# Softmax normalisation of every second half sequence moved from GpSimd to VectorE in a fused transformer layer

## The chip, the cores and the metric

The kernel runs on one core of a Trainium2 chip. The metric is the time of one execution on the device in microseconds, as the median of several runs. A profiled execution leaves a trace, and a page that sums it up. In the trace PE is TensorE's matrix multiply, PEld its weight load, DVE is VectorE, ACT is ScalarE, POOL is GpSimd, and SP is the queue that issues the DMAs.

## What is computed

One transformer layer on `x` (128 sequences, 128 tokens, 256 features) with a context of the same shape: self-attention, cross-attention, and a gated feed-forward block. Attention has 16 heads of 16 features. Queries, keys, values and the softmax weights are rounded to 8 bits.

```
h1 = ln(x);  x = attn(h1, h1) + x
h2 = ln(x);  x = attn(h2, context) + x
h3 = ln(x);  a, g = split(h3 @ w1 + b1);  x = (a * gelu(g)) @ w2 + b2 + x

attn:  sim  = fq(q) @ fq(k).T * SCALE          # per head, 128 x 128
       attn = softmax(sim)
       out  = (fq(attn, dw) @ fq(v)) @ wo + bo
```

`fq(attn, dw)` divides the softmax weight by the step `dw` and rounds it to 0..255. In the kernel the division by the row sum, the division by `dw` and the rounding are one instruction that writes an 8-bit number: that is what the text calls normalising.

## The kernel before

Four sequences make a group, and there are 32 groups. The program is a pipeline over groups: one **pass** of 16 **steps** does the first attention of one group (steps 0 to 7) and the second attention of the group before (steps 8 to 15). Each step is one half of a sequence: 8 heads, and `t % 2` says which half and which of two buffers `r` it uses. Between these lie the pass's matrix products, listed by step in `JOBS`: transposes of the three layer norms (`ctxT`, `ln1T`, `ln2T`, `ln3T`), the q, k and v products, the output products `wo1` and `wo2`, and the feed-forward products `gate`, `up` and `down`. Passes 3 to 30 are a hardware loop; those before and after are written out. Each engine has its order fixed in its `body`, and semaphores join them.

The chain of step t, with the names that the texts use:

- **scores(t)** on TensorE (L533) write `S`. It waits until exps(t-2) have read the same buffer.
- **max(t)** on VectorE (`row_max`, L747) and **shift(t)** (`max_shift`, L754): the negated row maximum, then its scaled form.
- **exps(t)** on ScalarE (L597): 8 activations of 128 columns into `ex`. Those of a half head group for which `ACT_SUMS` asks it also give the row sum; each such activation is followed by an accumulator read. exps(t) wait for shift(t), and for norm(t-2), which reads the same buffer of `ex`.
- **row sum(t)** on VectorE (L771) for the heads that ScalarE did not sum, and **inv(t)** (`sum_inverse`, L779), the reciprocal.
- **norm(t)** on GpSimd (`normalise`, L952): 8 instructions, one a head, from `ex` and `inv_total` into the low bytes of `pn`.
- **turn(t)**: SP issues a transposing DMA from `pn` to `pt`, and **pv(t)** on TensorE (L549) reads `pt`.

VectorE's order in step t is: row sum and inv of step t-1 (with the output products of the step before between them), max(t+1), the transposes' second halves (`hq_lo`, `hf_lo`, L804), shift(t+1), the casts of q and k (`qb` L791, `km` L793 and L794), other jobs, and in steps 0, 3 and 4 the statistics of a layer norm (L875, L880). GpSimd does norm(t-1) in step t, then in steps 1, 4 and 5 the four small instructions of a layer norm's scale (`ln_rstd`, L963 to L968), and in steps 4, 12 and 15 one addition of a bias row over 128x1024 (`with_bias`, L971: into `xb2`, `xb3`, `xr`). ScalarE applies the layer norms (`ln_norm`, L632) in steps 2, 5 and 6. TensorE does in step t (t even) scores(t+1), the first jobs, scores(t+2), the rest of the jobs and pv(t-2); at an odd t the jobs and pv(t-2).

Where a step number runs past 15, scores(0) and the like belong to the next pass.

Of the kernel before, what the change touches and what calls it, by code (L numbers as in the profile page):

```python
# [27 lines left out]
I8, U8, U16, I32 = mybir.dt.int8, mybir.dt.uint8, mybir.dt.uint16, mybir.dt.int32  # L28
ALU = mybir.AluOpType
# [3 lines left out]
P = 128  # L33
# [9 lines left out]
SCALE = DH ** -0.5  # L43
STEPS = 16
LOOP = 10
ACT_SUMS = (2, 2, 2, 2, 1, 1, 1, 0, 1, 1, 1, 0, 1, 1, 1, 2)


JOBS = [
# [105 lines left out]
def build(nc, a, out):  # L155
    ctx = ExitStack()
    with ctx:
# [3 lines left out]
        def sem(name):  # L161
            return ctx.enter_context(nc.semaphore(name))
# [68 lines left out]
        emptied = [sem(f"emptied{b}") for b in range(NL)]  # L231
        scores_done = sem("scores_done"); pv_done = sem("pv_done")
        max_done = sem("max_done"); shift_done = sem("shift_done"); exp_done = sem("exp_done")
        total_done = sem("total_done"); inv_done = sem("inv_done"); norm_done = sem("norm_done")
        pt_in = [sem(f"pt_in{r}") for r in range(2)]; o_done = sem("o_done")
        hi_done = {k: sem(f"{k}_hi") for k in ("ctxT", "ln1T", "ln2T", "ln3T")}
        bn_done = [sem(f"bn_done{s}") for s in (1, 2, 3)]
# [22 lines left out]
        def wait(eng, s, value):  # L260

            if not isinstance(value, int) or value > 0:
                eng.wait_ge(s, value)
# [72 lines left out]
        def _(sp):  # L336
# [31 lines left out]
            def turn(it, t):  # L368
                n, r = it.duo(t), t % 2

                sp.wait_ge(norm_done, n + 1)
                sp.sem_inc(sp_waited, 1)
                wait(sp, pv_done, n - 1)
                sp.sem_inc(sp_waited, 1)
                sp.dma_start_transpose(pt[:, r, :, :], pn[:, r, :].bitcast(F16)).then_inc(pt_in[r], 16)
# [206 lines left out]
        def _(act):  # L582
# [5 lines left out]
            def exps(it, t, q):  # L588

                n, r, att = it.duo(t), t % 2, t // 8  # L590
                if q == 0:
                    act.wait_ge(shift_done, n + 1)

                    wait(act, norm_done, n - 1)
                for h in range(4 * q, 4 * q + 4):
                    kw = {"accum_out": total[:, r, h:h + 1]} if q >= 2 - ACT_SUMS[t] else {}
                    last = act.activation(ex[:, r, h * P:(h + 1) * P], S[:, 2 * r + q, (h % 4) * P:(h % 4 + 1) * P],  # L597
                                          ACT.Exp, bias=shift[:, r, h:h + 1], scale=scale_reg[att], **kw)
                last.then_inc(exp_done, 1)
# [67 lines left out]
        def _(dve):  # L667
# [105 lines left out]
            def sum_inverse(it, t):  # L773
                n, r = it.duo(t), t % 2
                if ACT_SUMS[t] < 2:
                    dve.wait_ge(total_done, total_count(it, t))

                wait(dve, norm_done, n - 1)
                dve.reciprocal(inv_total[:, r, :], total[:, r, :]).then_inc(inv_done, 1)  # L779

            def cast(it, kind, arg):

# [120 lines left out]
            def body(it):  # L903
                for t in range(STEPS):
                    b1, t1 = it.back(t - 1)
                    if b1.has_duo(t1):
                        row_sum(b1, t1)
                    for j in b1.step_jobs(t1):
                        if late(b1, t1, *j):
                            job(b1, *j)  # L910
                    if b1.has_duo(t1):
                        sum_inverse(b1, t1)

                    f, ft = it.ahead(t + 1)
                    if f.has_duo(ft):
                        row_max(f, ft)
                    jobs = [j for j in it.step_jobs(t) if not late(it, t, *j)]
                    turns = 2 if jobs and jobs[0][0].endswith("T") else 0
                    if t % 2 and jobs and jobs[0][0] == "wo1":
                        turns = 1  # L920
                    for j in jobs[:turns]:
                        job(it, *j)
                    if f.has_duo(ft):
                        max_shift(f, ft)
                    for kind, arg in b1.step_jobs(t1):
                        if kind in ("q1", "k1", "q2", "k2"):
                            cast(b1, kind, arg)
                    for j in jobs[turns:]:
                        job(it, *j)
                    layer_norms(it, t)  # L930
# [5 lines left out]
        def _(pool):  # L936
# [6 lines left out]
            def normalise(it, t):  # L943

                n, r, att = it.duo(t), t % 2, t // 8
                pool.wait_ge(inv_done, n + 1)

                wait(pool, pt_in[r], unit(it, t) * 16)
                pool.sem_inc(pool_waited, 1)
                low = pn[:, r, :].bitcast(U8).rearrange("p (h k b) -> p h k b", k=P, b=2)  # L950
                for h in range(8):
                    last = pool.tensor_scalar(low[:, h, :, 0], ex[:, r, h * P:(h + 1) * P],  # L952
                                              inv_total[:, r, h:h + 1], inv_delta[:, 4 * att + 3:4 * att + 4],
                                              ALU.mult, ALU.mult)
                last.then_inc(norm_done, 1)

            def ln_rstd(it, st, g):

# [15 lines left out]
            def body(it):  # L974
                i = it.i
                for t in range(STEPS):
                    b1, t1 = it.back(t - 1)
                    if b1.has_duo(t1):
                        normalise(b1, t1)
                    if t == 1 and it.has(-1):  # L980
                        ln_rstd(it, 1, i - 1)
# [42 lines left out]
```

## Time and profile before

| | |
|---|---|
| median of 3 runs | 3039.15 us (3035.19 to 3050.45) |
| the profiled execution | 3049.39 us, of it span 3047.6 us |
| mean granted TensorE clock | 0.96 of full |
| busy share of the span | PE 86%, POOL 74%, ACT 72%, DVE 69%, PEld 65% |
| matmul instructions | 16476 |
| instructions on DVE, ACT, POOL | 4384, 8062, 4582 |

The share of an engine is an average over the program. Matmuls are pipelined, so a busy PE is not PE at its peak. "Idle before" an instruction is put down to the engine whose semaphore came last.

### The profile page before, as it was taken

The numbers are of one execution on the slowest core, as the hardware profiler recorded it, in microseconds if no ns is written. First come the engines' busy times: TensorE is split into PE (matmuls) and PEld (weight loads), VectorE is DVE, ScalarE is ACT, GpSimd is POOL, SyncE is SP. The second block draws the span as 40 slices with busy tenths as digits, with TensorE's granted clock in tenths as the row PEclk, the third lists the DMA queues.
The fourth block names the chain that finished last, engine by engine and source line by source line (L and its number), as shares of the span: only waits on it lengthen the run. The fifth ranks groups of instructions, "written<-read, shape, count | busy, mean of one in ns | idle before, by whom it ended". The sixth has DMA issues, their size and how long they took to land.

```text
span 3047.6 us, 65749 instructions
## 1 busy us (share of the span) xinstructions
PE 2627.2 (86%) x16476; PEld 1967.5 (65%) x16476; DVE 2104.5 (69%) x4384; ACT 2195.6 (72%) x8062; POOL 2250.0 (74%) x4582
## 2 busy tenths in 40 slices
PE   2567988898988998888899888888988888898888
PEld 2345666666666666666666666666666666666666
DVE  3477777777777777777777777777777777777652
ACT  0467777777777777877777787777778777777752
POOL 0478787777878777787877778787777878777741
PEclk9778999999999999999999999999999999999999
DMA  3233233333333333333333333333333333333311
GB/s 88 49 67 67 63 78 73 72 67 76 70 66 73 77 70 70 76 70 67 73 77 70 70 76 70 66 73 77 70 69 74 69 70 70 77 70 69 63 35 28
DMA packets 617875, 209.88 MB, mean 69 GB/s; under 512 B 548304, under 2 KB 617296, under 8 KB 617296
## 3 DMA queue, kind: packets, MB, share of 16 engines
q1 hardware_dynamic: 617552, 207.06, 32.1%
q14 instruction: 301, 2.47, 0.3%
q8 instruction: 22, 0.36, 0.1%
HBM read 55.99 MB, written 16.78 MB: 24 GB/s over the span
## 4 chain that ended last, share of the span: by engine, by line
PE 40%; ACT 15%; POOL 14%; issue 12%; DVE 10%; DMA 7%; DVEq 1%; SPq 1%; POOLq 0%; ACTq 0%
PE L L452 18%; PE L L473 13%; POOL pn L952 12%; ACT ex L597 9%; DMA pt<-pn 7%; PE L L444 4%; ACT L597 3%; PE S L533 2%; DVE negmax L747 2%; PE O L549 2%; ACT h L632 2%; DVE bn L875 1%; DVE total L771 1%; POOL rstd L966 1%; ACT hq_hi L612 1%
## 5 line engine op out<-in xcount | busy, mean ns | idle before, releaser
L952 POOL TENSOR_SCALAR pn<-ex,inv_total,inv_delta 128x128 uint8<-128x128 f32 x4096 | 1858.8, 476 | 598.4 <-DVE inv_total L779 584.4
L597 ACT ACTIVATE ex<-S,shift 128x128 f32<-128x128 f32 x4096 | 1309.7, 397 | 399.6 <-POOL pn L952 388.3
L747 DVE TENSOR_REDUCE negmax<-S 128x8 f32<-128x1024 f32 x512 | 616.4, 1204 | 260.7 <-PE S L533 255.8
L597 ACT ACTIVATION_READ_ACCUMULATOR ex<-S,shift 128x1 f32 x2432 | 567.3, 233 | 0.0
L473 PE MATMUL L<-w,y 128*128 128x256 f32 x2048 | 491.3, 395 | 3.4 <-DVE xb L849 1.7
L473 PEld LDWEIGHTS L<-w,y 128*128 128x128 f32 x2048 | 404.7, 202 | 61.9 <-DVE xb L849 3.1
L452 PE MATMUL L<-hf_hi,w_hi 128*128 128x512 f32 x1024 | 434.5, 424 | 0.8 <-DVE y L844 0.8
L452 PE MATMUL L<-hf_lo,w_hi 128*128 128x512 f32 x1024 | 405.9, 396 | 0.0
L452 PE MATMUL L<-hf_hi,w_lo 128*128 128x512 f32 x1024 | 404.7, 395 | 0.0
L533 PE MATMUL S<-km,qb 32*128 32x256 bf16 x2048 | 210.1, 283 | 164.9 <-ACT ex L597 143.2
L549 PE MATMUL O<-pt,vp 128*32 128x128 f16 x4096 | 217.0, 227 | 133.4 <-DMA pt<-pn 129.7
L771 DVE TENSOR_REDUCE total<-ex 128x4 f32<-128x512 f32 (+1 forms) x352 | 272.3, 773 | 70.5 <-ACT ex L597 70.5
L549 PEld LDWEIGHTS O<-pt,vp 128*32 128x32 bf16 x4096 | 124.9, 97 | 296.0 <-DMA pt<-pn 166.9
L473 PE MATMUL L<-wo,o 128*128 128x256 f32 x1024 | 286.2, 403 | 0.6 <-ACT o L604 0.6
L844 DVE SCALAR_TENSOR_TENSOR y<-L,ff_bias,gelu 128x512 f32<-128x512 f32 x256 | 185.6, 743 | 87.7 <-PE L L452 87.3
L533 PEld LDWEIGHTS S<-km,qb 32*128 32x128 bf16 x2048 | 59.6, 93 | 281.5 <-ACT ex L597 205.5
L622 ACT ACTIVATE q<-L,qk_bias 128x512 int8<-128x512 f32 x192 | 132.0, 714 | 150.5 <-PE L L452 150.5
L452 PEld LDWEIGHTS L<-hf_hi,w_hi 128*128 128x128 f32 x1024 | 193.2, 189 | 62.6 <-issue 20.3
L625 ACT ACTIVATE gelu<-L,ff_bias 128x512 f32<-128x512 f32 x256 | 169.9, 687 | 87.8 <-PE L L452 87.1
L452 PEld LDWEIGHTS L<-hf_hi,w_lo 128*128 128x128 f32 x1024 | 192.9, 188 | 47.4
L452 PEld LDWEIGHTS L<-hf_lo,w_hi 128*128 128x128 f32 x1024 | 193.5, 189 | 40.3
L473 PEld LDWEIGHTS L<-wo,o 128*128 128x128 f32 x1024 | 184.3, 194 | 38.8 <-issue 8.2
(98 smaller groups left out, 4231.3 us busy)
## 6 DMA issues: line engine op xcount, KB each, us to landing
xin<-in_x SPq DMA_DIRECT2D x32, 512.0 KB, 3.8
xr<-in_x SPq DMA_DIRECT2D x32, 512.0 KB, 3.8
xin<-in_ctx SPq DMA_DIRECT2D x32, 512.0 KB, 3.9
out<-xb SPq DMA_DIRECT2D x64, 256.0 KB, 2.2
pt<-pn SPq DMA_TRANSPOSE x512, 3.1
ex<-in_ff_w SPq DMA_DIRECT2D x2, 1024.0 KB
w<-in_ff_w SPq DMA_DIRECT2D x1, 1024.0 KB, 7.4
ex<-in_a_wq SPq DMA_DIRECT2D x2, 256.0 KB
```

Source lines behind the costliest of these rows:

```text
L444: last = pe.transpose(L[it.bank(kind, c)][:, s * P:(s + 1) * P], src[:, s, c * P:(c + 1) * P], ident_f[:, :])
L452: last = pe.matmul(dst, w(x, c), h(y, c), start=n == 0, stop=n == 3 * blocks - 1)
L473: last = pe.matmul(dst, h(c), w(c), start=c == 0, stop=c == blocks - 1)
L533: last = pe.matmul(S[:, p, c * 256:(c + 1) * 256].rearrange("p (h k) -> p h k", h=2), qb[att][rows, c, s * P:(s + 1) * P], km[att][rows, c ...
L549: last = pe.matmul(O[32 * p:32 * p + 32, c * P:(c + 1) * P], vp[att][:, s, par, 4 * c + p, :], pt[:, r, 4 * q + 2 * c + par, :], start=par ...
L597: last = act.activation(ex[:, r, h * P:(h + 1) * P], S[:, 2 * r + q, (h % 4) * P:(h % 4 + 1) * P], ACT.Exp, bias=shift[:, r, h:h + 1], sca ...
L622: act.activation(q8[:, st, k % 2, :], L[bank][:, :], ACT.Identity, bias=bias).then_inc(emptied[bank], 1)
L625: act.activation(gelu[:, arg % 4, :], L[bank][:, :], ACT.Gelu, bias=ff_bias[:, FB + arg:FB + arg + 1]).then_inc(emptied[bank], 1)
L747: dve.tensor_reduce(negmax[:, r, :], heads(S[:, 2 * r:2 * r + 2, :].rearrange("p a n -> p (a n)")), AX.X, ALU.max, negate=True).then_inc(m ...
L771: dve.tensor_reduce(total[:, r, 0:m], heads(ex[:, r, 0:m * P]), AX.X, ALU.add).then_inc(total_done, 1)
L844: dve.scalar_tensor_tensor(out=y[:, arg, :], in0=L[bank][:, :], scalar=ff_bias[:, arg:arg + 1], in1=gelu[:, arg % 4, :], op0=ALU.add, op1= ...
L952: last = pool.tensor_scalar(low[:, h, :, 0], ex[:, r, h * P:(h + 1) * P], inv_total[:, r, h:h + 1], inv_delta[:, 4 * att + 3:4 * att + 4], ...
```

## The change

In odd steps (the second half of each sequence) the normalisation is no longer done by GpSimd in 8 instructions. VectorE does it in one `scalar_tensor_tensor` over 128x1024, with the reciprocal spread over the columns of each head. It stands in VectorE's order behind max(t+2) and shift(t+2) of the next half and ahead of the casts, the other jobs and the layer norm's statistics. The semaphore `norm_done` becomes two, one for each buffer. `ACT_SUMS` asks ScalarE for all row sums in the odd steps: 4 more in steps 5, 9 and 13, 8 more in steps 7 and 11. The VectorE row sums of those steps go away.

```
-ACT_SUMS = (2, 2, 2, 2, 1, 1, 1, 0, 1, 1, 1, 0, 1, 1, 1, 2)
+ACT_SUMS = (2, 2, 2, 2, 1, 2, 1, 2, 1, 2, 1, 2, 1, 2, 1, 2)
...
-        total_done = sem("total_done"); inv_done = sem("inv_done"); norm_done = sem("norm_done")
+        total_done = sem("total_done"); inv_done = sem("inv_done")
+        norm_done = [sem(f"norm_done{r}") for r in range(2)]
...
             def turn(it, t):
                 n, r = it.duo(t), t % 2
 
-                sp.wait_ge(norm_done, n + 1)
+                sp.wait_ge(norm_done[r], unit(it, t) + 1)
...
                     act.wait_ge(shift_done, n + 1)
 
-                    wait(act, norm_done, n - 1)
+                    wait(act, norm_done[r], unit(it, t))
...
-                wait(dve, norm_done, n - 1)
+                wait(dve, norm_done[r], unit(it, t))
                 dve.reciprocal(inv_total[:, r, :], total[:, r, :]).then_inc(inv_done, 1)
+
+            def normalise(it, t):
+
+                n, r, att = it.duo(t), t % 2, t // 8
+                dve.wait_ge(inv_done, n + 1)
+
+                wait(dve, pt_in[r], unit(it, t) * 16)
+                dve.sem_inc(dve_waited, 1)
+                low = pn[:, r, :].bitcast(U8).rearrange("p (h k b) -> p h k b", k=P, b=2)
+                dve.scalar_tensor_tensor(out=low[:, :, :, 0], in0=heads(ex[:, r, :]),
+                                         scalar=inv_delta[:, 4 * att + 3:4 * att + 4],
+                                         in1=inv_total[:, r, :].unsqueeze(2).to_broadcast([P, 8, P]),
+                                         op0=ALU.mult, op1=ALU.mult).then_inc(norm_done[r], 1)
...
                     if f.has_duo(ft):
                         max_shift(f, ft)
+                    if b1.has_duo(t1) and t1 % 2:
+                        normalise(b1, t1)
                     for kind, arg in b1.step_jobs(t1):
                         if kind in ("q1", "k1", "q2", "k2"):
                             cast(b1, kind, arg)
...
-                last.then_inc(norm_done, 1)
+                last.then_inc(norm_done[r], 1)
...
-                    if b1.has_duo(t1):
+                    if b1.has_duo(t1) and t1 % 2 == 0:
                         normalise(b1, t1)
```

On VectorE in step 0 of the loop, from shift(1) to inv(0) (`bn` and `mv` are the layer norm's statistics, `xb` the result of a `down` product), stood before:

```order
L754 TENSOR_SCALAR shift<-negmax,score_scale 128x8
L263 ISA
L263 REGISTER_ALU x2
L875 BN_STATS bn<-xa 128x6 x4
L880 BN_AGGR mv<-bn 128x2 x4
L768 ISA
L847 REGISTER_ALU
L849 TENSOR_TENSOR xb<-L,xb 128x256
L263 REGISTER_ALU
L779 RECIPROCAL inv_total<-total 128x8
```

and now stands:

```order
L755 TENSOR_SCALAR shift<-negmax,score_scale 128x8
L264 REGISTER_ALU
L790 SCALAR_TENSOR_TENSOR pn<-ex,inv_delta,inv_total 128x1024
L264 ISA
L264 REGISTER_ALU x2
L889 BN_STATS bn<-xa 128x6 x4
L894 BN_AGGR mv<-bn 128x2 x4
L769 ISA
L861 REGISTER_ALU
L863 TENSOR_TENSOR xb<-L,xb 128x256
L264 ISA
L780 RECIPROCAL inv_total<-total 128x8
```

norm(15) now stands ahead of the statistics, of `xb` and of inv(0), for which GpSimd's norm(0) waits.

On VectorE in step 6, from the second half of `ln3T` to the two casts of q for the second attention, stood before:

```order
L804 TENSOR_TENSOR hf_lo<-L,hf_hi 128x512
L754 TENSOR_SCALAR shift<-negmax,score_scale 128x8
L288 REGISTER_ALU
L791 CAST qb<-q 128x512
L288 REGISTER_ALU
L791 CAST qb<-q 128x512
```

and now stands:

```order
L818 TENSOR_TENSOR hf_lo<-L,hf_hi 128x512
L755 TENSOR_SCALAR shift<-negmax,score_scale 128x8
L264 REGISTER_ALU
L790 SCALAR_TENSOR_TENSOR pn<-ex,inv_delta,inv_total 128x1024
L289 REGISTER_ALU
L805 CAST qb<-q 128x512
L289 REGISTER_ALU
L805 CAST qb<-q 128x512
```

norm(5) now stands between shift(7) and the casts that scores(8) read.

On GpSimd, from norm(2) to the end of the scale of the second layer norm in steps 3 and 4, stood before:

```order
L952 TENSOR_SCALAR pn<-ex,inv_total,inv_delta 128x128 x8
L946 REGISTER_ALU
L952 TENSOR_SCALAR pn<-ex,inv_total,inv_delta 128x128 x8
L263 REGISTER_ALU
L963 TENSOR_SCALAR neg_mean<-mv 128x4
L964 TENSOR_SCALAR var_eps<-mv 128x4
L965 ISA
L966 TENSOR_TENSOR rstd<-var_eps,minus_half 128x4
L967 REGISTER_ALU
L968 TENSOR_TENSOR offset<-neg_mean,rstd 128x4
```

and now stands:

```order
L968 TENSOR_SCALAR pn<-ex,inv_total,inv_delta 128x128 x8
L264 REGISTER_ALU
L979 TENSOR_SCALAR neg_mean<-mv 128x4
L980 TENSOR_SCALAR var_eps<-mv 128x4
L981 ISA
L982 TENSOR_TENSOR rstd<-var_eps,minus_half 128x4
L983 REGISTER_ALU
L984 TENSOR_TENSOR offset<-neg_mean,rstd 128x4
```

norm(3) is gone from this place, so the scale, and the addition into `xb2` behind it, follow norm(2) at once.

## Rows read from the trace of the kernel before

**Rows 1.** The page's first part: busy us (share of the span) and instructions.

```profile
PE 2627.2 (86%) x16476; PEld 1967.5 (65%) x16476; DVE 2104.5 (69%) x4384; ACT 2195.6 (72%) x8062; POOL 2250.0 (74%) x4582
```

**Rows 2.** Waits in one pass (1482.67 to 1571.44 us): total, times, longest.

```profile
ACT ex L597 <- POOL pn L952: 11.9, 7, 3.1
...
ACT q L622 <- PE L L452: 4.0, 3, 1.9
PE S L533 <- ACT ex L597: 3.8, 4, 1.0
...
PE O L549 <- DMA pt<-pn: 3.3, 3, 2.9
```

**Rows 3.** Timeline of PE: start, us, instruction [idle before <- releaser]; scores(0), scores(4), pv(1).

```profile
1563.29 0.39 PE L533 MATMUL S<-km,qb 32*128 32x256 bf16 x4 [0.51 <-DVE km L794]
...
1584.02 0.39 PE L533 MATMUL S<-km,qb 32*128 32x256 bf16 x4 [0.88 <-ACT ex L597]
...
1590.20 0.52 PE L549 MATMUL O<-pt,vp 128*32 128x128 f16 x8 [2.85 <-DMA pt<-pn]
```

**Rows 4.** Busy time of the engines and granted clock (PEclk) behind that wait.

```profile
1590.20:1593.60 3.40, 3.40 (x22) 2.70 (x23) 2.25 (x7) 2.15 (x6) 3.07 (x9) 0.52 0.56 133
```

**Rows 5.** Timeline of POOL: an addition of step 12, norm(0), norm(1) and norm(2).

```profile
1550.10 2.41 POOL L971 TENSOR_TENSOR xb<-x,bias_row 128x1024 f32<-128x1024 f32 x1
...
1577.47 3.48 POOL L952 TENSOR_SCALAR pn<-ex,inv_total,inv_delta 128x128 uint8<-128x128 f32 x8 [1.38 <-DVE inv_total L779]
...
1583.02 7.66 POOL L952 TENSOR_SCALAR pn<-ex,inv_total,inv_delta 128x128 uint8<-128x128 f32 x16
```

**Rows 6.** Timeline of DVE: shift(13), row sum(13), statistics of step 0, inv(0).

```profile
1551.14 1.39 DVE L754 TENSOR_SCALAR shift<-negmax,score_scale 128x8 f32<-128x8 f32 x1
...
1559.82 0.68 DVE L771 TENSOR_REDUCE total<-ex 128x4 f32<-128x512 f32 x1
...
1574.72 1.39 DVE L875 BATCH_NORM_STATS2 bn<-xa 128x6 f32<-128x256 f32 x4
...
1576.97 0.19 DVE L779 RECIPROCAL inv_total<-total 128x8 f32<-128x8 f32 x1
```

**Rows 7.** Groups by line and form, DVE, first 100 us: busy us, mean ns.

```profile
L707 DVE TENSOR_TENSOR w_lo<-ex,w_hi 128x2048 fp32r<-128x2048 f32 x2 | 4.6, 2292 | 0.1
...
L707 DVE TENSOR_TENSOR k_lo<-ex,k_hi 128x512 fp32r<-128x512 f32 x2 | 1.4, 692 | 0.1
```

**Rows 8.** Timeline of ACT: exps(7), exps(2), a layer norm, exps(3).

```profile
1520.12 2.23 ACT L597 ACTIVATE ex<-S,shift 128x128 f32<-128x128 f32 x8
...
1581.06 0.37 ACT L597 ACTIVATE ex<-S,shift 128x128 f32<-128x128 f32 x1 [1.53 <-POOL pn L952]
...
1584.56 2.12 ACT L632 ACTIVATE h<-xa,offset,rstd 128x256 f32<-128x256 f32 x4
1586.99 0.37 ACT L597 ACTIVATE ex<-S,shift 128x128 f32<-128x128 f32 x1 [0.32 <-POOL pn L952]
```

**Rows 9.** Timeline of DVE, steps 3 to 6: aggregate, inv(4), casts of q.

```profile
1590.30 0.38 DVE L880 BATCH_NORM_AGGREGATE mv<-bn 128x2 f32<-128x6 f32 x4 [0.16 <-DVE bn L875]
...
1597.38 0.19 DVE L779 RECIPROCAL inv_total<-total 128x8 f32<-128x8 f32 x1
...
1606.32 0.75 DVE L791 CAST qb<-q 128x512 bf16<-128x512 int8 x2
```

**Rows 10.** Timeline of POOL in step 4: ln_rstd and the addition into `xb2`.

```profile
1594.56 0.26 POOL L963 TENSOR_SCALAR neg_mean<-mv 128x4 f32<-128x4 f32 x1
...
1596.72 2.39 POOL L971 TENSOR_TENSOR xb<-xa,bias_row 128x1024 f32<-128x1024 f32 x1 [0.21 <-issue]
```

**Rows 11.** Timeline of PE, steps 5 and 6: `ln3T` and scores(8).

```profile
1603.56 1.06 PE L444 MATMUL L<-ident_f,h 128*128 128x128 f32 x8 [1.38 <-ACT h L632]
...
1608.01 0.39 PE L533 MATMUL S<-km,qb 32*128 32x256 bf16 x4
```

**Rows 12.** Timeline of ACT, step 6: the first half of exps(6).

```profile
1603.32 1.12 ACT L597 ACTIVATE ex<-S,shift 128x128 f32<-128x128 f32 x4
```

## The prediction

> **What bounds the kernel now.** I read the page's busy shares first: no engine is full, TensorE is nearest with 86%, GpSimd has 74% [rows 1]. So the question is which waits end last, and I went to the waits of one pass, which is 88.77 us long [rows 2]. ScalarE waits 11.9 us in a pass for GpSimd's normalisation before it may write `ex` again. TensorE waits 3.8 us for exps and 3.3 us for transposed weights. A wait counts where TensorE, the busiest engine, stands still, so I then read its timeline for where these lie. Nearly all that the change can touch is between step 14 and step 4 of the next pass: 0.51 us before scores(0), behind VectorE's casts; 0.88 us before scores(4), behind exps(2); and 2.85 us before pv(1), behind the transpose of `pn` [rows 3]. After that last wait, in which TensorE did nothing, the granted clock is 0.52 for 3.4 us, in the main the lower of the two levels, 1.2 instead of 2.4 GHz [rows 4]; 3.4 x 0.48 = 1.6 us of work are lost by it. The prize is thus some 5 us in a pass.
>
> Who is late there? GpSimd did norm(0) from 1577.47, and norm(1) only from 1583.02, with a layer norm's scale between; pv(1) waits for the transpose of that norm(1) [rows 5]. norm(0) itself had waited 1.38 us for inv(0), and VectorE, which makes it, has no idle time before the rows from 1574.72 to 1576.97: its own queue is the chain there [rows 6]. So the stretch is a chain VectorE, GpSimd, ScalarE, and the change takes work from the second and gives it to the first.
>
> **The price of a normalisation.** On GpSimd it is 3.48 us [rows 5]; 8 of 16 go, 27.8 us in a pass. On VectorE no row shows it. The nearest are the instructions with two f32 streams from SBUF: 692 ns for 512 columns, 2292 for 2048 [rows 7], so 1.042 ns a column and 159 ns fixed: 159 + 1024 x 1.042 = 1226 ns. I take 1.2 us to the start of the next instruction and 1.25 to the end. Below that I see no bound, since both rows run at one rate; above it lies a wait for GpSimd, taken up below. VectorE gains 8 x 1.2 = 9.6 us in a pass, and loses the row sums of steps 5, 9 and 13 (0.68 each [rows 6]) and of 7 and 11 (twice that at most), 4.8 at most: it is no fuller than GpSimd was, so throughput is not the matter.
>
> **More sums on ScalarE.** Eight activations without sums take 2.23 us, eight with them 2.96 (1581.06 to scores(4) at 1584.02 [rows 3, 8]), 0.09 us for a sum, 28 x 0.09 = 2.5 us in a pass. I cost it at nothing: in steps 5 and 13 ScalarE's next work is q and k evictions, for which it waits 4.0 us in a pass anyway [rows 2], in 7 and 11 TensorE has four products to do. Without that cover it is 2.5 us. On SP's queue the turns stay in the order of the steps, and norm(1) still ends after norm(0), so no transpose is held by an earlier one.
>
> **Following the stretch.** What stands behind the new instruction on VectorE is late by its price.
>
> Step 14: norm(13) stands ahead of the casts of k that scores(0) wait for. 1.2 less the row sum of 0.68 makes +0.5: the wait of 0.51 becomes 1.0, and TensorE and VectorE go on 0.5 late.
>
> Step 0: norm(15) stands ahead of the statistics and of inv(0), +1.2 more. With no idle time before them [rows 6], inv(0) moves by 1.7 to 1578.7, norm(0) runs from 1579.2 to 1582.7, exps(2) go from 1581.06 to 1582.8, and scores(4) from 1584.02 to 1585.7. TensorE was only 0.5 late, so its wait there grows from 0.88 to 2.1.
>
> Steps 2 and 3: norm(1) now runs on VectorE and ends near 1584, three us sooner, so pv(1) waits for nothing: that stall goes. But next comes scores(5), which needs exps(3). These waited 0.32 for GpSimd before [rows 8], so ScalarE was free at 1586.67; with exps(2) 1.7 later they start at 1588.4 and end at 1591.3. scores(5) stood at 1590.7, right behind pv(1), so they are 0.6 late. The stall of 2.85 has become one of 2.1 and one of about 1.9.
>
> The clock: the trace has half clock behind 2.85 us [rows 4] and full speed behind 1.38 (eight transposes in 1.06 us [rows 11]). Two us lie between. The gain is 0 to 1.6; I take it that the lower level does not come behind scores(5), so from there TensorE is 0.6 - 1.6 = -1.0 against before, 1.0 early; the bounds are -1.0 and +0.6.
>
> Step 4: the statistics of the second layer norm, one of step 3's last, move by about 1.5, their aggregate from 1590.30 to 1591.8 [rows 9]. GpSimd, without norm(3), starts the scale at 1592.5 and the addition into `xb2` 2.16 later [rows 10], at 1594.65, to 1597.05. VectorE, behind the aggregate, does inv(3), max(5), two `hq_lo` and shift(5), 2.75 us, and has norm(3) ready at 1594.85. Here two engines meet on SBUF. shift(13), an instruction over 8 columns, took 1.39 us from 1551.14 and ended at 1552.53, just behind a GpSimd addition that ended at 1552.51 [rows 5, 6]. That is a different instruction, and norm(3) may run beside: the wait is 0 to 2.2 us. I take 2.2, as in the nearest row. The Trainium skill (SBUF — State Buffer, Who interferes with whom) says that a VectorE instruction with two SBUF inputs contends with a GpSimd one that reads SBUF, and that the loser is blocked for the whole instruction; by that rule the wait is the 2.2 too, while by no contention it would be 0. No run here shows this pair yet.
>
> Then norm(3) runs to 1598.3. Behind it on VectorE stand the other statistics and `xb`, 2.25 us as from 1574.72 to 1576.97 [rows 6], and a row sum of 0.6: inv(4) moves from 1597.38 [rows 9] to 1601.1, norm(4) ends 0.5 + 3.48 later at 1605.0, and exps(6), at 1603.32 before [rows 12], wait for it, 1.7 late. The early TensorE is stopped by this.
>
> Step 6: from exps(6) to the casts of q took 3.0 us (1603.32 to 1606.32 [rows 9, 12]); from 1605.0 that is 1608.0. norm(5) stands ahead of the casts: 1609.25. They take 0.75, so scores(8) start at 1610.0 instead of 1608.01 [rows 11]: **2.0 us late**. From there to step 13 TensorE has products to do and the odd normalisations lie behind its scores, where VectorE waits; nothing is given back.
>
> **The sum.** 30 passes' worth of 32 (the ends run without neighbours) x 2.0 = +60 us. The profiled execution took 3049.4 (span 3047.6), so 3109; the median of the runs is 10.2 lower, and the forecast is 3039 + 60 = **3099**.
>
> **Rivals.** *norm(3) is not held by `xb2`.* Then it ends at 1596.1, norm(4) at 1602.9, before exps(6) need it. TensorE reaches `ln3T` 1.0 early or, at half clock, 0.6 late, and norm(5) takes some 1.0 from it: 0 to +1.0 in a pass, 3039 to 3069. For it: 0.2 us decide who comes first. Against it: if GpSimd is first at all, the row of shift(13) says how long it lasts.
>
> *Faster: VectorE has room in step 0.* If norm(15) does not delay inv(0), exps(2) stay at 1581.06, exps(3) start at 1586.67, scores(5) at 1589.7, 1.0 sooner; the clock gives 1.6; norm(5) takes 1.2 back: -1.4 to -1.6 in a pass, 30 x -1.5 = -45, 2994. For it: ScalarE's 11.9 us of waits are for GpSimd alone [rows 2]. Against: the queue without idle time [rows 6]. It decides at inv(0) being less than 0.3 later against scores(0).
>
> *A second stretch at half clock*, behind the wait before `ln3T`, which grows from 1.38 [rows 11]: +0.8 more, 30 x 2.8, 3123.
>
> **Chances.** The forecast 0.46, with a range of its own of 3080 to 3118; norm(3) free 0.25; faster 0.22; second stretch 0.07. 0.5% is 15 us, about what a measurement of this kernel can tell. Of the free case 0.18 lies within it and 0.07 above, so faster 0.22, same 0.18, slower 0.60. The range from 2990 to 3123 leaves out about half of the faster case and half of the last.
>
> **What the profile would show.** Right: no wait before pv(1); waits near 2 us before scores(4) and scores(5), with exps as releaser; VectorE in step 4 standing in norm(3) for over 3 us; ScalarE's wait for GpSimd in step 2 as long as before, and new ones for VectorE in step 5; the casts before scores(8) as releaser. GpSimd's busy time falls by 0.89 ms or so (32 x 27.8), VectorE's rises by about 0.15. Wrong: if inv(0) keeps its distance to scores(0), if norm(3) takes 1.25 us beside `xb2`, or if the clock stays at its upper level all pass and `ln3T` no longer waits.

## The result and the profile after

The changed kernel takes 3116.78 us (median of 4 runs, 3104.39 to 3124.96), the kernel before beside it 3040.24. The ratio is 1.0244, with a 95% interval of 1.0198 to 1.029: 2.4% slower. The profiled execution took 3112.13 us, span 3110.3, mean granted clock 0.944 (0.96 before).

From the page of the changed kernel, the busy times of part 1 and the instruction queue of part 3 (packets, MB, share):

```profile
PE 2673.4 (86%) x16476; PEld 1997.2 (64%) x16476; DVE 2269.4 (73%) x4480; ACT 2268.3 (73%) x8958; POOL 1362.0 (44%) x2534
...
q14 instruction: 164, 1.34, 0.2%
```

GpSimd lost 888 us of work and VectorE took 165 us more [rows 1]. No engine is full, and yet TensorE's busy time rose by 46 us with the same 16476 matrix instructions: it worked more of the time at half clock, 1.2 in place of 2.4 GHz.

TensorE's timeline of one pass, the rows that answer to [rows 3, 11]: scores(0), scores(4), pv(1), scores(5), `ln3T`, scores(8). The bracket is the idle time before the instruction and what ended it.

```profile
1505.92 0.39 PE L534 MATMUL S<-km,qb 32*128 32x256 bf16 x4 [0.65 <-DVE km L808]
...
1527.36 0.39 PE L534 MATMUL S<-km,qb 32*128 32x256 bf16 x4 [1.78 <-ACT ex L598]
...
1530.64 0.41 PE L550 MATMUL O<-pt,vp 128*32 128x128 f16 x8
1532.87 0.39 PE L534 MATMUL S<-km,qb 32*128 32x256 bf16 x4 [1.81 <-ACT ex L598]
...
1546.03 1.06 PE L445 MATMUL L<-ident_f,h 128*128 128x128 f32 x8 [1.41 <-ACT h L633]
...
1551.45 0.40 PE L534 MATMUL S<-km,qb 32*128 32x256 bf16 x4 [0.90 <-DVE qb L805]
```

pv(1) no longer waits (2.85 us before). In its place stand a longer wait before scores(4) and a new one before scores(5). Passes of a second kind look different. There scores(4) also wait 1.78 us, scores(5) only 0.41, and the output product `wo1` stands for 2.3 us until VectorE has emptied its PSUM bank (`xb`):

```profile
1435.12 0.46 PE L534 MATMUL S<-km,qb 32*128 32x256 bf16 x4 [1.78 <-ACT ex L598]
...
1440.63 0.39 PE L534 MATMUL S<-km,qb 32*128 32x256 bf16 x4 [0.41 <-ACT ex L598]
...
1451.48 1.22 PE L474 MATMUL L<-wo,o 128*128 128x256 f32 x4 [2.32 <-DVE xb L863]
```

In the trace the two kinds differ in length: 9 of 26 loop passes are of the first kind and take 89.9 to 90.0 us, 17 are of the second and take 92.2 to 92.8, where a pass took 89.2 before. So most of the loss is made in the second kind.

Behind the waits before scores(4) and `wo1` the clock is at its lower level in this pass; in the first one it is so behind scores(5) alone. Two windows of this pass, then two of the first one (columns as in [rows 4]; the clock is the number behind the five engines):

```profile
1434.90:1438.30 3.40, 3.12 (x22) 2.58 (x23) 2.85 (x7) 3.40 (x12) 2.75 (x7) 0.56 0.65 157
1452.40:1459.20 6.80, 5.66 (x27) 4.27 (x27) 4.43 (x9) 6.23 (x21) 4.63 (x11) 0.50 0.20 39
1534.30:1537.70 3.40, 3.40 (x9) 2.68 (x9) 3.40 (x4) 2.34 (x11) 2.96 (x5) 0.50 0.17 30
1552.00:1560.00 8.00, 8.00 (x51) 6.04 (x45) 2.75 (x7) 7.25 (x23) 3.49 (x8) 1.00 0.44 98
```

The waits between 700 and 2500 us (some 20 passes: total, times, longest) give the same places:

```profile
ACT ex L598 <- POOL pn L968: 193.3, 75, 4.6
...
PE S L534 <- ACT ex L598: 106.7, 99, 1.8
ACT ex L598 <- DVE pn L790: 89.4, 39, 4.5
...
PE L L474 <- DVE xb L863: 32.2, 14, 2.4
```

And this is VectorE in step 4, with the addition on GpSimd that starts in the same 0.02 us:

```profile
1536.19 2.40 DVE L755 TENSOR_SCALAR shift<-negmax,score_scale 128x8 f32<-128x8 f32 x1
1538.50 1.27 DVE L790 SCALAR_TENSOR_TENSOR pn<-ex,inv_delta,inv_total 128x1024 uint8<-128x1024 f32 x1
```

```profile
1536.21 2.35 POOL L987 TENSOR_TENSOR xb<-xa,bias_row 128x1024 f32<-128x1024 f32 x1 [0.21 <-issue]
```

shift(5), an instruction over 8 columns, takes 2.40 us; it is over when the addition is over, and norm(3) stands behind it. In the pass of the second kind the same shift takes 2.42 us, and `xb` stands in the queue behind it; the wait of `wo1`, which ends at 1451.48, ends with it:

```profile
1445.07 2.42 DVE L755 TENSOR_SCALAR shift<-negmax,score_scale 128x8 f32<-128x8 f32 x1
...
1451.01 0.42 DVE L863 TENSOR_TENSOR xb<-L,xb 128x256 f32<-128x256 f32 x1
```

In the first kind TensorE has stood 1.4 us longer before scores(5), so it comes to `wo1` later and finds the bank empty.

**An account by passes.** For 26 loop passes of each trace I took the length, TensorE's idle time (gaps over 0.15 us between its matrix instructions) and the time at a granted clock of 0.5. Half of that time counts as lost: the 16 instructions of a `down` product take 3.62 us at full clock, and 5.31 us where the clock is at half for 3.4 us of it, 1.69 more:

```profile
1534.12 5.31 PE L474 MATMUL L<-w,y 128*128 128x256 f32 x16
...
1546.93 3.62 PE L474 MATMUL L<-w,y 128*128 128x256 f32 x16
```

| kernel | median us | pass | idle | at half clock | pass - idle - half of the last |
|---|---|---|---|---|---|
| before | 3038 | 89.17 | 9.00 | 3.81 | 78.3 |
| changed | 3117 | 91.61 | 9.64 | 8.14 | 77.9 |
| xb2 first | 3030 | 88.80 | 8.86 | 2.89 | 78.5 |
| casts first | 3075 | 90.47 | 8.89 | 6.70 | 78.2 |
| norm(15) back | 3210 | 95.55 | 12.06 | 10.24 | 78.4 |
| norm(15) back, loop moved | 3086 | 90.58 | 9.71 | 5.51 | 78.1 |
| norms only | 3126 | 91.99 | 10.22 | 7.48 | 78.0 |
| sums only | 3076 | 90.47 | 9.61 | 4.33 | 78.7 |
| sums only, loop moved | 3034 | 88.66 | 8.82 | 2.36 | 78.7 |
| before, loop moved | 3036 | 88.72 | 8.76 | 3.41 | 78.3 |
| changed, loop moved | 3169 | 93.34 | 10.38 | 9.98 | 78.0 |
| both orders | 3018 | 88.58 | 7.06 | 6.17 | 78.4 |
| three edits | 3001 | 87.60 | 7.10 | 3.41 | 78.8 |
| norm before shift | 3128 | 92.17 | 10.79 | 6.70 | 78.0 |

The last column stays between 77.9 and 78.8 us, though the passes differ by 8 us: idle time and clock account for nearly all of the differences. The change added 0.64 us of idle time to a pass and 4.3 us at half clock, which is 2.2 us of work; with -0.4 us in the last column that is the +2.44.

### The profile page after: what moved, and what is told of

Read it like the earlier page. It is cut to its first block, busy times and chain, and to the rows that moved or that the text cites. A ratio compares the mean times of both kernels' runs of the same rounds, so it can differ in the third digit from the quotient of the medians.

```text
span 3110.3 us, 64632 instructions
## 1 busy us (share of the span) xinstructions
PE 2673.4 (86%) x16476; PEld 1997.2 (64%) x16476; DVE 2269.4 (73%) x4480; ACT 2268.3 (73%) x8958; POOL 1362.0 (44%) x2534
## 3 DMA queue, kind: packets, MB, share of 16 engines
q14 instruction: 164, 1.34, 0.2%
## 4 chain that ended last, share of the span: by engine, by line
PE 42%; ACT 17%; DVE 16%; issue 11%; POOL 8%; DMA 5%; DVEq 1%; SPq 0%; POOLq 0%; ACTq 0%
PE L L453 21%; PE L L474 13%; ACT ex L598 10%; POOL pn L968 8%; DMA pt<-pn 5%; PE L L445 3%; DVE pn L790 3%; DVE shift L755 3%; ACT L598 2%; ACT h L633 2%; PE O L550 2%; DVE bn L889 2%; PE S L534 2%; DVE negmax L748 2%; DVE hq_lo L818 1%
## 5 line engine op out<-in xcount | busy, mean ns | idle before, releaser
L598 ACT ACTIVATE ex<-S,shift 128x128 f32<-128x128 f32 x4096 | 1385.6, 399 | 474.7 <-POOL pn L968 309.2
L968 POOL TENSOR_SCALAR pn<-ex,inv_total,inv_delta 128x128 uint8<-128x128 f32 x2048 | 937.0, 478 | 1454.0 <-DVE inv_total L780 1435.5
L598 ACT ACTIVATION_READ_ACCUMULATOR ex<-S,shift 128x1 f32 x3328 | 798.8, 240 | 0.0
L474 PE MATMUL L<-w,y 128*128 128x256 f32 x2048 | 507.5, 405 | 3.4 <-DVE xb L863 1.7
L474 PEld LDWEIGHTS L<-w,y 128*128 128x128 f32 x2048 | 415.2, 207 | 66.6 <-DVE xb L863 3.1
L790 DVE SCALAR_TENSOR_TENSOR pn<-ex,inv_delta,inv_total 128x1024 uint8<-128x1024 f32 x256 | 329.6, 1287 | 0.5 <-issue 0.3
L755 DVE TENSOR_SCALAR shift<-negmax,score_scale 128x8 f32<-128x8 f32 x512 | 196.8, 384 | 11.7
```

What stands on the lines that cost most here:

```text
L474: last = pe.matmul(dst, h(c), w(c), start=c == 0, stop=c == blocks - 1)
L755: dve.tensor_scalar(shift[:, r, :], negmax[:, r, :], score_scale[:, t // 8:t // 8 + 1], None, ALU.mult).then_inc(shift_done, 1)
L790: dve.scalar_tensor_tensor(out=low[:, :, :, 0], in0=heads(ex[:, r, :]), scalar=inv_delta[:, 4 * att + 3:4 * att + 4], in1=inv_total[:, r, ...
```

## The experiments

**Theory.** The forecast's own: VectorE, now with 8 normalisations more, is late in its own queue in three places (norm(15) in step 0, norm(3) beside `xb2` in step 4, norm(5) ahead of the casts in step 6), and the time follows from there. Rival: the loss is made elsewhere, by ScalarE's row sums or in a place that the forecast doesn't name. The first four kernels undo one part each, or do one alone.

**1. xb2 first.** GpSimd does the addition into `xb2` ahead of the layer norm's scale, so that it doesn't meet shift(5) and norm(3).

```diff
-                    if t == 4 and it.has(-2):
-                        ln_rstd(it, 2, i - 2)
                     if t == 4 and it.has(-1):
...
                         with_bias(xb2, xa, 1).then_inc(xb2_done, 1)
+                    if t == 4 and it.has(-2):
+                        ln_rstd(it, 2, i - 2)
```

> Step 4's addition into xb2 is put ahead of the layer norm's scale on GpSimd, where GpSimd idles 2.0 to 3.2 us after norm(2); all else as changed. Collision theory (VectorE's shift(5), held 2.4 us by this addition, makes norm(3), xb and wo1 late, and the stall before wo1 brings the second stretch at half clock): shift(5) takes 0.25 us, the waits before exps(5) (3.2 to 4.4 us) fall by 2 us, half-clock time falls from 8.1 to about 3.4 us a pass, and 30 passes x 1.7 us = 50 us come back: about 3065 us, ratio near 1.008. Rival (the lateness is that of scores(4) and scores(5), from norm(15) in step 0): under 10 us comes back, 3107 to 3117. Rival (more sums on ScalarE are the cost): no change.

Measured: 3030.2 us (3024.2 to 3031.56), ratio to before 0.9961 (0.9946 to 0.9976). One swap of the order gives back 87 us, more than the whole loss. VectorE in step 4 of this kernel:

```profile
1409.51 0.22 DVE L755 TENSOR_SCALAR shift<-negmax,score_scale 128x8 f32<-128x8 f32 x1
1409.64 1.28 DVE L790 SCALAR_TENSOR_TENSOR pn<-ex,inv_delta,inv_total 128x1024 uint8<-128x1024 f32 x1
...
1413.25 0.42 DVE L863 TENSOR_TENSOR xb<-L,xb 128x256 f32<-128x256 f32 x1
```

GpSimd's addition is then over before shift(5) starts:

```profile
1404.85 2.35 POOL L987 TENSOR_TENSOR xb<-xa,bias_row 128x1024 f32<-128x1024 f32 x1
1407.29 0.23 POOL L979 TENSOR_SCALAR neg_mean<-mv 128x4 f32<-128x4 f32 x1
```

shift(5) takes 0.22 us again. `xb`, behind the other statistics and a row sum, comes in time, and `wo1` waits no more (mean idle before it 1.58 us a pass in the changed kernel, none here). The wait before scores(4) stays, 1.75 us. The time at half clock goes from 8.14 to 2.89 us a pass. The expectation had foreseen that (8.1 to 3.4), but counted 1.7 us a pass for everything; by the table the clock alone gives 2.6 and idle time 0.8, of which the last column takes back 0.6. That is why it fell short. The swap was not run on the kernel before. There, in the loop, a shift meets this addition only in its last 0.4 us and takes 0.28 to 0.45 us, so the order had little to cost.

**2. Casts first.** The casts of q and k stand ahead of the normalisation on VectorE.

```diff
-                    if b1.has_duo(t1) and t1 % 2:
-                        normalise(b1, t1)
                     for kind, arg in b1.step_jobs(t1):
                         if kind in ("q1", "k1", "q2", "k2"):
                             cast(b1, kind, arg)
+                    if b1.has_duo(t1) and t1 % 2:
+                        normalise(b1, t1)
```

> On VectorE the casts of q and k stand ahead of the odd normalisation again (steps 2, 6 and 14); all else as changed. Queue theory: the wait before scores(8) (0.9 us behind the casts) goes and that before scores(0) falls from 0.65 to about 0.2, together 1.2 us a pass, 30 x 1.2 = 36 us: about 3080 us, ratio 1.013. Rival (these two waits only move the stall on to exps(8) and exps(10), which already stall TensorE): under 10 us. Collision theory alone predicts no change, since xb2 still meets shift(5).

Measured: 3074.58 us (three runs, 3057.41 to 3086.3; a fourth took 3109.15), ratio 1.0104 (1.0056 to 1.0152): some 40 us less than the changed kernel, about as expected, though its runs lie far apart.

**3. norm(15) back on GpSimd.**

```diff
-                    if b1.has_duo(t1) and t1 % 2:
+                    if b1.has_duo(t1) and t1 % 2 and t1 != 15:
                         normalise(b1, t1)
...
-                    if b1.has_duo(t1) and t1 % 2 == 0:
+                    if b1.has_duo(t1) and (t1 % 2 == 0 or t1 == 15):
                         normalise(b1, t1)
```

> norm(15) alone goes back to GpSimd; the other seven odd normalisations of a pass stay on VectorE. Queue theory (norm(15) ahead of the statistics delays inv(0), norm(0), exps(2), scores(4) and scores(5) by 1.2 us): the wait of 1.8 us before scores(4) falls to about 0.7, and 1.0 to 1.2 us a pass come back, 30 to 36 us: about 3083 us, ratio 1.014. Rival (clock): what counts is whether the half-clock stretches go; if the one behind scores(4) goes in the five of eight passes that have it, 1.5 us more come back in these, about 3055. Rival (collision sets the pass, the time before it is slack): under 10 us.

Measured: 3210.25 us (3203.93 to 3218.9), ratio 1.0552 (1.0533 to 1.0571). This is 93 us more than the changed kernel where 34 less were expected; the theory fails here, or something else came in. VectorE's waits for the jobs `x` between 700 and 2500 us, and the instruction queue of the page:

```profile
DVE x L852 <- issue: 97.3, 19, 5.4
```

```profile
q14 instruction: 299, 2.45, 0.2%
```

Once in each pass VectorE stands still for 5.1 us, and it waits for nothing that the profile shows. It is the first tensor instruction behind the loop's branch. The instruction queue brought 299 packets, where the changed kernel has 164.

**4. Sums only.** The kernel before with the new `ACT_SUMS` and nothing else.

```diff
-ACT_SUMS = (2, 2, 2, 2, 1, 1, 1, 0, 1, 1, 1, 0, 1, 1, 1, 2)
+ACT_SUMS = (2, 2, 2, 2, 1, 2, 1, 2, 1, 2, 1, 2, 1, 2, 1, 2)
```

> The kernel before with the changed table of row sums alone: ScalarE makes 28 more sums a pass (2.5 us), VectorE loses the row sums of steps 5, 7, 9, 11 and 13. Forecast's term of zero: between -0.5 us a pass, as the casts before scores(0) come one row sum of 0.68 us earlier, and 0: 3025 to 3040 us, ratio 0.995 to 1.0. Rival (the sums are on the path): up to 2.5 us a pass, 75 us, 3115, ratio 1.024, which would explain the whole result.

Measured: 3076.28 us (3073.5 to 3081.03), ratio 1.0118 (1.0102 to 1.0134). Missed too: it was to cost nothing. Here as well VectorE is longer at the turn of the loop, 3.6 us from the branch to the next instruction.

**A new theory for 3 and 4.** The trace's records of VectorE, its branches and semaphore operations included, say what happens at the turn. In the third kernel the branch is followed by 2.78 us of nothing, then two instructions, then 2.6 us of nothing. In the changed kernel the next instruction comes 0.23 us behind the branch. Its loop starts two instructions further on (574 records stand ahead of it, 572 in the third kernel). That would be so if a block of the program ended there and VectorE had to fetch the next one. The trace's DMA records bear it out: in the third kernel a packet of the instruction queue moves in each of the two gaps (in one pass the branch ends at 1172.32, and the packets go from 1173.27 to 1173.61 and from 1176.11 to 1176.42). The packets of the instruction queue have 8 KB each (1.34 MB in 164). The Trainium skill (Trainium Architecture — The Big Picture, The software stack) gives an instruction 64 bytes; 128 instructions to a packet is an estimate from that. Counted in blocks of 128, the loop of the changed kernel (319 instructions from the start of a block) lies over three. The three kernels that stall lie over four: before (306 instructions, 21 ahead of that block's end, 2.81 us behind the branch), sums only (295, 37 ahead) and norm(15) back (316, two ahead). The theory: a loop of VectorE over three blocks stays in the engine, one over four is fetched anew in each pass. It can be tried by moving the loop without touching it: semaphore increments that nobody waits for, once, ahead of VectorE's first pass. The rival is that the waits are what their names say.

**5. Norms only.** The changed kernel with the old `ACT_SUMS` (edit 4 the other way round); by the new theory its loop lies over three blocks.

> The changed kernel with the old table of ScalarE's row sums: only the normalisations of the second halves move. VectorE takes 11 more row sums a pass (half-width ones of 0.68 us), ScalarE has them less. If the sums on ScalarE cost nothing of themselves (the 37 us of the run with the sums alone being the longer turn of VectorE's loop there, 3.8 us in place of 2.5), the later inv and max on VectorE make this kernel somewhat slower than the changed one: 3125 us, 3100 to 3160. Rival: the row sums load ScalarE, whose exponentials everything waits for, and are what the change costs: 3080 us, 37 us under the changed kernel.

Measured: 3126.32 us (3123.75 to 3128.09), ratio 1.0292 (1.0275 to 1.0309), and 0.23 us behind the branch. So the whole loss is in the normalisations; the sums give back some 10 us.

**6. Before, loop moved.**

```diff
+            for _ in range(60):
+                dve.sem_inc(dve_waited, 1)
             run(dve, body)
```

> The kernel before, with 60 semaphore increments that nobody waits for ahead of VectorE's first pass (once, some 2 us at most): the computation is the same, only VectorE's loop stands 59 instructions later in its program. Theory: the idle time before x at the turn of the loop (2.5 us a pass) is VectorE fetching its own instructions, which it has to do where the loop lies over four of the 8 KB packets of the instruction queue and not where it lies over three; here it lies over three. The wait of x at the loop's turn goes to about nothing, the queue's packets fall from 301 towards 200, and of 28 x 2.5 = 70 us as much comes back as is on the path: 2969 to 3020 us, about 2990. Rival: the idle time is a wait for TensorE's output, as the view of waits names it, and stays: 3039 us.

Measured: 3036.3 us (3032.62 to 3042.1), ratio 0.9996 (0.9987 to 1.0006). The fetch is gone, as the queue shows:

```profile
q14 instruction: 166, 1.36, 0.1%
```

The time behind the branch is 0.23 us instead of 2.81, and the queue brings 135 packets less, five for each turn of the loop. But the time of the kernel is the same, within what can be measured, where 2990 was expected: the fetch had cost nothing, for other waits took its place. Between 700 and 2500 us VectorE now waits 52.3 us for TensorE before `xb`, 13.0 with the fetch. The mechanism was right and its price wrong.

**7. norm(15) back, loop moved** (edits of 3 and 6, with 40 increments).

> The run with norm(15) back on GpSimd (3210 us), with 40 semaphore increments that nobody waits for ahead of VectorE's first pass. Theory: its 5.1 us of idle before x in each pass are two fetches of VectorE's code, because its loop starts two instructions ahead of the end of a packet; with the loop 39 instructions later they go: 3210 - 28 x 4 = about 3095 us, 3065 to 3120, and the wait of TensorE for x (2.1 us a pass) goes with them. Rival: norm(15) on GpSimd is itself what costs, by a later x or pv(15): 3210 us, the idle time before x unchanged.

Measured: 3086.16 us (3082.83 to 3087.68), ratio 1.0156 (1.0139 to 1.0173): 124 us less than the same kernel with its loop elsewhere, and 31 less than the changed one. The 5.1 us are gone. The first expectation of the third experiment, 3083, was right for the edit; the place of the code had covered it. TensorE's wait before scores(4) is 0.63 us in a pass instead of 1.78.

**8. Changed, loop moved** (edit of 6, with 110 increments, so that the loop comes to lie over four blocks).

> The changed kernel with 110 semaphore increments that nobody waits for ahead of VectorE's first pass (once, about 3 us). Theory: its loop, which now starts at the first instruction of a packet and lies over three, comes to lie over four packets of 8 KB and is fetched anew in each pass: an idle time of 2.5 to 4 us at the turn of the loop on VectorE, packets of the instruction queue from 164 to about 300, and 3117 + 28 x 2.5 = 3187 us, 3140 to 3240. Rival 1: instructions come in units of twice that size, so that the loop still lies over two of them: 3120 us and no idle time. Rival 2: the place of the code doesn't matter: 3120 us.

Measured: 3168.55 us (3163.57 to 3171.52), ratio 1.0431 (1.0412 to 1.0451): 52 us more than the changed kernel. 2.74 us stand behind the branch, and

```profile
q14 instruction: 300, 2.46, 0.2%
```

The same fetch that costs nothing in the kernel before comes with 1.7 us more a pass here: scores(4) wait 3.02 us instead of 1.78. Only 0.2 of these 1.2 us are inv(0) being later. The rest is made on GpSimd. norm(0) takes 4.51 us there, because its last instruction takes 1.50 us instead of 0.45, in each of the 26 passes, beside VectorE's norm(1), which starts within 0.05 us of it:

```profile
1548.19 4.51 POOL L970 TENSOR_SCALAR pn<-ex,inv_total,inv_delta 128x128 uint8<-128x128 f32 x8 [6.14 <-DVE inv_total L780]
```

```profile
1551.22 1.33 DVE L790 SCALAR_TENSOR_TENSOR pn<-ex,inv_delta,inv_total 128x1024 uint8<-128x1024 f32 x1
```

In the changed kernel norm(1) starts 0.2 us behind the start of that last instruction, and norm(0) takes its 3.49 us:

```profile
1520.87 3.49 POOL L968 TENSOR_SCALAR pn<-ex,inv_total,inv_delta 128x128 uint8<-128x128 f32 x8 [5.93 <-DVE inv_total L780]
```

```profile
1524.11 1.32 DVE L790 SCALAR_TENSOR_TENSOR pn<-ex,inv_delta,inv_total 128x1024 uint8<-128x1024 f32 x1
```

So the fetch moved VectorE's normalisation onto GpSimd's, and this second meeting of the two engines makes the larger part of that wait's growth.

**9. Sums only, loop moved** (edits of 4 and 6).

> The run with the sums alone (3076 us), with 60 semaphore increments that nobody waits for ahead of VectorE's first pass, so that VectorE's loop lies over three packets again. Theory: more row sums on ScalarE cost nothing, and the 37 us of that run were its longer turn of the loop (3.6 us from the branch to the next instruction, 2.8 before): 3020 to 3042 us, about 3035, with 0.2 us behind the branch. Rival: the sums load ScalarE's queue, and the 37 us are theirs: 3070 us.

Measured: 3033.88 us (3031.75 to 3039.28), ratio 0.9989 (0.998 to 0.9998). More row sums on ScalarE cost nothing.

**10. Both orders** (edits of 1 and 2).

> The changed kernel with the bias addition xb2 ahead of the small layer-norm operations of step 4 on GpSimd, and the casts ahead of the second halves' normalisations on VectorE. Alone these gave 3030 and 3080 us. If the casts' 36 us came from scores(8) and add to the other: 3000 us. If what they gave was the second stretch of half clock behind wo1, which the first edit already does away with (TensorE's wait there went from 1.58 us a pass to none): 3028 us, 3015 to 3035; I take this one. A loop pass should be 78.3 us plus TensorE's idle time plus half of its time at half clock, as in the ten runs before.

Measured: 3018.31 us (3016.28 to 3023.39), ratio 0.9937 (0.9924 to 0.9951), 12 us less than the first edit alone. TensorE's idle time fell from 8.86 to 7.06 us a pass, but the time at half clock rose from 2.89 to 6.17, which took most of it away.

**11. Three edits** (both orders, norm(15) back, the loop over three blocks).

> Both orders, and norm(15) on GpSimd again, with 40 semaphore increments ahead of VectorE's first pass so that its loop lies over three packets. In the changed kernel norm(15) back on GpSimd gave 31 us, by scores(4) (its wait 1.78 to 0.63 us a pass). If that holds here, 1.1 us a pass come off: about 2995 us, 2975 to 3020, the fastest of all. Rival: the lateness goes on to scores(5), whose wait was 1.8 us a pass there, and nothing is left: 3028 us.

Measured: **3001.13 us** (2999.73 to 3001.51), ratio 0.9875 (0.986 to 0.989), faster than both kernels. The waits between 700 and 2500 us that answer to those of the changed kernel above:

```profile
PE S L534 <- ACT ex L598: 83.8, 84, 1.4
...
ACT ex L598 <- DVE pn L790: 50.0, 40, 1.7
...
PE L L474 <- DVE xb L863: 3.4, 13, 0.4
```

Alone, the three edits took 87, some 40 and 31 us from the changed kernel; together 116. They share a part.

**12. Norm before shift.** Is it the normalisation, too, that an addition on GpSimd holds?

```diff
-                    if f.has_duo(ft):
-                        max_shift(f, ft)
                     if b1.has_duo(t1) and t1 % 2:
                         normalise(b1, t1)
+                    if f.has_duo(ft):
+                        max_shift(f, ft)
```

> The changed kernel with each second half's normalisation ahead of the shift of the next half in place of behind it, on VectorE. In step 4 norm(3) then stands where shift(5) started together with the addition xb2 on GpSimd (2.35 us) and took 2.40 us. If it is the normalisation, with its two inputs in SBUF, that an addition on GpSimd holds, norm(3) takes 2.3 to 3.6 us here in place of 1.28; if only the short shift with one input is held, norm(3) stays at 1.28 us and shift(5) behind it shows 1.3 us or more. The time: every odd step's exponentials come up to 1.3 us later, 3117 to 3200 us, about 3160; rival: the exponentials have that much room, 3117 us.

Measured: 3127.59 us (3125.92 to 3130.69), ratio 1.0293 (1.0277 to 1.0308). VectorE in step 4, and the addition on GpSimd:

```profile
1452.04 3.45 DVE L790 SCALAR_TENSOR_TENSOR pn<-ex,inv_delta,inv_total 128x1024 uint8<-128x1024 f32 x1
1455.41 0.22 DVE L755 TENSOR_SCALAR shift<-negmax,score_scale 128x8 f32<-128x8 f32 x1
```

```profile
1452.05 2.35 POOL L987 TENSOR_TENSOR xb<-xa,bias_row 128x1024 f32<-128x1024 f32 x1 [0.21 <-issue]
```

norm(3) took 3.45 us, 2.2 more than its 1.28. Whichever of the two starts beside the addition is held until its end. The time is only 11 us more than the changed kernel's, where 43 were expected. Here too norm(0) on GpSimd takes 4.50 us instead of 3.48, and scores(4) wait 2.79 us.

## Why the prediction was right, and where it was not

The direction was right, and the 3117 lies in the range, 18 us above the forecast. That it lies so near is luck, as the sum below shows. The steps, one by one.

**The price of a normalisation: right.** 1.27 us in step 4 and 1.29 in the mean of all (predicted 1.25); GpSimd's busy time fell by 888 us (0.89 ms), VectorE's rose by 165 (150).

**More sums cost nothing: right**, shown by run 9 (3034 against 3036). Run 4 seemed to say otherwise, until the loop was moved.

**Steps 14 and 0: right in kind, somewhat large.** scores(0) wait 0.65 us (predicted 1.0), scores(4) 1.78 (predicted 2.1). inv(0) starts 14.45 us behind scores(0) where it was 13.68, so it is 0.8 later against scores(0) and not 1.2:

```profile
1520.37 0.19 DVE L780 RECIPROCAL inv_total<-total 128x8 f32<-128x8 f32 x1
```

The rival with room in step 0 wanted less than 0.3, and is false. The working took the kernel before's VectorE queue as it was, with its fetch of 2.8 us at the loop's turn in it; the changed program happened to lose it. ScalarE's wait for GpSimd ahead of exps(2), which was to stay as it was, grew from 1.53 to 2.62 us.

**The stall of pv(1) becomes one before scores(5): right.** 1.81 us in the pass shown (predicted 1.9), though in the mean of 26 passes only some 0.8, for the passes of the second kind have 0.2 to 0.5.

**The clock: wrong in sign.** The step took it that "the lower level does not come behind scores(5)", a gain of 1.6 us a pass. Half clock came there (window 1534.30) or already behind scores(4) (window 1434.90), and in the second kind of pass a second time behind `wo1`, for 6.8 us. In place of -1.6 us stood +2.2. The rival with a second stretch had the right idea with a chance of 0.07, but it put the stretch behind the wait before `ln3T`, which hardly grew (1.38 to 1.41).

**Step 4: right in the delay, not in the instruction.** norm(3) is 2.2 us late because of `xb2`, as predicted. But the instruction held was shift(5) ahead of it (2.40 us), and norm(3), which was to stand there for over 3 us, took 1.27 when the addition was over. Run 12 shows that norm(3) in shift(5)'s place is held as well. The Trainium skill (SBUF — State Buffer, Who interferes with whom) had this for an instruction with two SBUF inputs, and the 3.45 us agree with it. That this was the decisive place is shown by run 1: without the meeting the kernel is faster than before. The rival in which norm(3) isn't held had its instruction right and was false in what it rested on, that norm(3) comes in time; the time that it gave, 3039 to 3069, was near what came without the hold (3030).

**Step 6 and "nothing is given back": half right.** scores(8) wait for the casts behind norm(5), 0.90 us in the pass shown and 0.28 in the mean, not 2.0 late on top of an early TensorE. Run 2, which does away with this wait and with the one before scores(0), gives some 40 us for both together. What the working missed lies one job earlier: the statistics and `xb` stand behind norm(3) too, and `xb` empties the PSUM bank for `wo1`. TensorE waits there 1.58 us a pass in the mean, in the passes of the second kind alone.

**The sum.** Predicted +2.0 us a pass, measured +2.44. It came out near because errors met. The working added 3.6 us of idle time and took off 1.6 for the clock; the table has 0.64 more of idle time and 2.2 more for the clock, with -0.4 in its last column. So the clock was 3.8 us too kind, while the hold before scores(8) was put too high. The fetch at the loop's turn went away without being foreseen, too; with it the kernel takes 52 us more (run 8, 3169 us, would have been outside the range).

What stays open: which waits bring the clock down. In most of its passes run 1 has 1.75 us before scores(4) without half clock behind it and 1.8 before scores(5) with it; in most of its own the changed kernel has half clock behind 1.78 before scores(4); run 10 has less idle time than run 1 and more half clock. The runs show the cost of the clock, not a rule for it.

## What to carry to other kernels

An instruction that goes to a new engine shifts what meets what. Here a meeting with the other engine cost 2.2 us in step 4 and 1.0 us in run 8, where a normalisation takes 1.28: read what the other engine runs at that moment, since another order of two pieces of GpSimd's work (run 1) was worth more than the whole change. Follow everything that stands behind it in the queue to the PSUM banks that it empties, and price a TensorE wait as idle time and look for half clock behind it as well: of the 2.44 us a pass here, 2.2 were the clock. Before an experiment in a hardware loop is believed, look at the instruction queue's packets and at the first instruction behind the branch: the place of the code alone moved the same computation by anything from nothing (run 6) to 124 us (run 7).

## What the hardware showed unexpectedly

- VectorE fetches instructions anew at the turn of a loop that lies over four blocks of 8 KB: 2.7 to 3.6 us from the branch to the next instruction, in four programs of four, with 299 to 301 packets in the instruction queue. Over three blocks it is 0.23 us with 163 to 168 packets, in ten programs of ten. In all 27 turns of each of the four a packet of the instruction queue moves inside that gap and has ended before VectorE goes on. As the unit of the count, of 64, 128, 256 and 512 instructions only 128 divides the loops into these four and these ten.
- Beside a GpSimd addition over 128x1024 with two SBUF inputs, VectorE's `tensor_scalar` over 8 columns took 2.40 us instead of 0.22, and 1.4 where it started 1.06 us into the addition; all 53 that started beside such an addition in the kernel before ended 0.02 to 0.03 us behind it. The normalisation with two inputs took 3.45 instead of 1.28. The reciprocal over 8 columns (0.19 us) and the batch statistics (0.41 us each, run 1) beside the same additions took no longer than elsewhere.
- It goes the other way, too: a GpSimd `tensor_scalar` over 128 columns took 1.50 us instead of 0.45 where VectorE's normalisation started within 0.05 us of it (run 8, 26 passes of 26); where the normalisation started 0.2 us behind it, it took 0.45 (the changed kernel).
